# A two-layer perceiver: one copy of the mask from DRAM, and layer 1's mask written as seeds and full-row matmuls

### What is the reference?

```python
# layer 0
scores = einsum('bhnd,bhtd->bhnt', q, k) * scale + attention_mask[:, None]
out = einsum('bhnt,bhtd->bhnd', softmax(scores), v) @ Wo.T + bo
# then self-attention of the 64 rows with rotary positions, and a feed-forward of 16 blocks, 4 of them chosen by a router
# layer 1
attn = where(causal_mask, -inf, einsum('bhqd,bhkd->bhqk', qh, kh) * scale)
out = einsum('bhqk,bhkd->bhqd', softmax(attn), vh) @ Wo.T + bo
# then an RWKV-7 scan over the 64 rows (r, w, k, v, a, b from x), group norm, gate,
# and a gated feed-forward with ternary weights: round(w / mean|w|) clipped to -1..1
```

### Which lines change?

The mask of layer 0 is loaded into 64 partitions and GpSimd copies it to the other 64; the bf16 table is split in two transfers, the first behind the first piece of context, and three instead of five mask pieces go ahead of the key stores. In layer 1, ScalarE writes four mask tiles of each chunk into PSUM, from a uint8 table that a new transfer brings, and the other three come by full-row matmuls against a table of halves. GpSimd, in place of ScalarE, expands the mask of layer 1, and makes the ternary weights in place of VectorE. Layer 1's keys are projected ahead of all but one unit of values, and fewer units are projected ahead of its attention. The combining matmuls of the heads are spread over the last chunks, and the scan's carry steps have one matmul outside their loop.

```diff
+N_CB = _lay([("ident", 128), ("rep", 128), ("neg", 128), ("half", 128), ("spread", 3 * PAIRS * QK)], CB)
...
+        seed1 = sb("seed1", [128, BCH * BANK, N], u8)
...
-                if k < ACH and (L == 0 or u % 3 < 2):
+                if k < ACH and (L == 0 or u != 2):
...
-        MASKS_FIRST, MASKS_LATER = 5, [3, 6]
+        MASKS_FIRST, MASKS_LATER = 3, [1, 3, 5, 7]
+        def carry_bank(c):
+            return (bank[c % 6][:, 0:128] if c % 6 < 2 else wide[c // 2 - 1][:, 512 * (c % 2):512 * (c % 2) + 128])
...
             sp.dma_start(w[:, 0:W_EARLY], w_d[:, 0:W_EARLY]).then_inc(ld_first, 16)
             sp.dma_start(cols[:, :], cols_d).then_inc(ld_first, 16)
             sp.dma_start(cf[:, 0:128], cf_d[:, 0:128]).then_inc(ld_first, 16)
-            for i in range(4):
+            load_ctx(0)
+            sp.dma_start(cb[:, 0:512], cb_d[:, 0:512]).then_inc(ld_bf, 16)
+            for i in range(1, 4):
                 load_ctx(i)
-            sp.dma_start(cb[:, :], cb_d).then_inc(ld_bf, 16)
+            sp.dma_start(cb[:, CB["spread"]], cb_d[:, CB["spread"]]).then_inc(ld_spread, 16)
             sp.dma_start(cf[:, 128:N_CF], cf_d[:, 128:N_CF]).then_inc(ld_tables, 16)
             def load_mask(piece):
                 a, b = BW * piece, BW * (piece + 1)
-                for half in range(2):
-                    sp.dma_start(mask[64 * half:64 * half + 64, a:b], mask0_d[:, a:b]).then_inc(ld_mask[piece], 16)
+                sp.dma_start(mask[0:64, a:b], mask0_d[:, a:b]).then_inc(ld_mask[piece], 16)
             def load_keys(L, p, piece, mid=False):
...
-                    if L == 1 and i == 3:
-                        sp.wait_ge(x_ready, 1)
-                        for half in range(2):
-                            sp.dma_start(mask_lo[64 * half:64 * half + 64, 0:T // 2].bitcast(i32),
-                                         mask1_d).then_inc(ld_mask1, 16)
...
+                        sp.dma_start(seed1[:, :, :].rearrange("p t n -> p (t n)"), mask1T_d).then_inc(ld_seed1, 16)
+                if L == 0:
+                    sp.wait_ge(a_maxed, ACH * PAIRS)
+                    for half in range(2):
+                        sp.dma_start(mask[64 * half:64 * half + 64, T - T // 4:T].bitcast(i32), mask1_d).then_inc(ld_mask1, 16)
...
+            def double_mask(j):
+                for c in range(*MASK_GROUPS[j]):
+                    pool.wait_ge(ld_mask[c], 16)
+                    pool.tensor_copy(mask[UPPER, BW * c:BW * (c + 1)], mask[0:64, BW * c:BW * (c + 1)]).then_inc(m_doubled, 1)
+                    pool.wait_ge(m_doubled, c + 1)
+            double_mask(0)
+            double_mask(1)
+                if j + 2 < len(MASK_GROUPS):
+                    double_mask(j + 2)
...
+            pool.wait_ge(ld_mask1, 32)
+            for c in range(BCH):
+                pool.wait_ge(b_scored, BCH * (PAIRS - 1) + c + 1)
+                pool.tensor_scalar(mask_hm[:, BW * c:BW * (c + 1)], mask[:, T - T // 4:T].bitcast(u8)[:, BW * c:BW * (c + 1)],
+                                   -BIG, None, ALU.mult).then_inc(m1_ready, 1)
-            pair_values(1, range(PAIRS))
+            pair_values(1, range(2))
+            pool.wait_ge(once("w_inv"), 1)
+            for i, name in enumerate(("gate", "up", "down")):
+                link("pool", pool, pool.tensor_scalar(wtmp[:, 0, :], W(name), winv[:, i:i + 1], 0.5, ALU.mult, ALU.is_gt))
+                link("pool", pool, pool.tensor_scalar(wtmp[:, 1, :], W(name), winv[:, i:i + 1], -0.5, ALU.mult, ALU.is_lt))
+                pool.tensor_tensor(wq[:, i, :], wtmp[:, 0, :], wtmp[:, 1, :], ALU.subtract).then_inc(once("ternary"), 1)
+                pool.wait_ge(once("ternary"), i + 1)
+            pair_values(1, range(2, PAIRS))
...
-                more(L, ACH if L == 0 else 2)
+                more(L, ACH if L == 0 else 1)
-                more(L, UNITS - BEFORE_A - upto[0] if L == 0 else 0)
+                more(L, UNITS - BEFORE_A - upto[0] if L == 0 else 1)
...
+                    u = wide[n % 2][:, 128 * i:128 * i + 128]
+                    t = slice(BW * c + 128 * i, BW * c + 128 * i + 128)
-                        u = wide[n % 2][:, 128 * i:128 * i + 128]
-                        mm(u, mask_hm[:, BW * c + 128 * i:BW * c + 128 * i + 128], constb("rep"), start=False, stop=False)
+                        mm(u, mask_hm[:, t], constb("rep"), start=False, stop=False)
+                    else:
+                        mm(u, mask_hm[:, t], constb("half"), start=False, stop=(i == BT - 1))
-                g = PAIRS * L + p
-                n = BCH * g + c
-                if L == 0:
-                    pe.wait_ge(seeded, n + 1)
-                    for i in range(BANK):
-                        last = tile_keys(L, p, c, i, start=False, stop=True, seeded_bank=True)
-                else:
-                    for i in range(BANK):
-                        tile_keys(L, p, c, i, start=(i == 0), stop=False)
-                    for j in range(BANK):
-                        for i, half in ((j, 0), (j + BANK, 64)):
-                            if i < BT:
-                                t = slice(128 * (BT * c + i), 128 * (BT * c + i) + 128)
-                                last = mm(wide[n % 2][:, 128 * i:128 * i + 128], mask_hm[half:half + 64, t],
-                                          constb("rep")[half:half + 64, :], start=False,
-                                          stop=(i in (BANK - 1, BT - 1)))
+                n = BCH * (PAIRS * L + p) + c
+                pe.wait_ge(seeded, n + 1)
+                for i in range(BANK):
+                    last = tile_keys(L, p, c, i, start=False, stop=True, seeded_bank=True)
-            def prime():
-                pe.wait_ge(evac["act"], UNITS)
+            def prime(L):
+                e, n = evac_count(L, UNITS - 1)
+                pe.wait_ge(evac[e], n)
...
+                        if p + 1 == PAIRS and c >= 3:
+                            combine(L, range(4 * (c - 3), min(4 * (c - 2), H - 2)))
-                            combine(L, range(0, H - 2))
-                pe.wait_ge(o_saved, PAIRS * L + heads[-1] // 2 + 1)
+                pe.wait_ge(o_saved, PAIRS * L + (PAIRS if H - 1 in heads else PAIRS - 1))
...
-            more(1, 5)
+            more(1, 3)
-            more(1, 1)
-            more(1, 3)
+            more(1, 2)
-            more(1, 3)
+            more(1, 2)
...
-            for c in range(SEGS - 1):
-                u = bank[c % 2][:, 0:128]
-                if c >= 2:
-                    pe.wait_ge(once("carry"), c - 1)
-                last = mm(u, bdU[:, c, :], ident, start=True, stop=(c == 0))
-                if c:
-                    pe.wait_ge(once("carry"), c)
-                    last = mm(u, bdP[:, c - 1, :], carryT[:, c - 1, :], start=False, stop=True)
-                last.then_inc(once("carried"), 1)
+            mm(carry_bank(0), bdU[:, 0, :], ident, start=True, stop=True).then_inc(once("carried"), 1)
+            pe.wait_ge(once("along"), len(ORDER))
+            for c in range(1, 6):
+                mm(carry_bank(c), bdU[:, c, :], ident, start=True, stop=False)
+            for c in range(1, SEGS - 1):
+                pe.wait_ge(once("carry"), c)
+                mm(carry_bank(c), bdP[:, c - 1, :], carryT[:, c - 1, :], start=False,
+                   stop=True).then_inc(once("carried"), 1)
+                if c == 1:
+                    mm(carry_bank(6), bdU[:, 6, :], ident, start=True, stop=False)
...
-                for c in range(*MASK_GROUPS[j]):
-                    act.wait_ge(ld_mask[c], 32)
+                act.wait_ge(m_doubled, MASK_GROUPS[j][1])
-            def seed(n):
-                if n < BCH * PAIRS:
+            def seed(L, n):
+                if n < BCH * PAIRS * (L + 1):
-                    if n >= 2:
+                    if n >= BCH * PAIRS * L + 2:
+                    held = (seed0, seed1)[L][:, BANK * c:BANK * c + BANK, :]
-                      seed0[:, BANK * c:BANK * c + BANK, :].unsqueeze(2).broadcast_to([128, BANK, 2, N]),
-                      ACT.Copy).then_inc(seeded, 1)
+                      held.unsqueeze(2).broadcast_to([128, BANK, 2, N]), ACT.Copy,
+                      scale=1.0 if L == 0 else -BIG).then_inc(seeded, 1)
-                if L == 0:
-                    act.wait_ge(primed, 1)
-                    act.wait_ge(ld_seed, 16)
-                    for n in range(2):
-                        seed(n)
+                act.wait_ge(primed, L + 1)
+                act.wait_ge((ld_seed, ld_seed1)[L], 16)
+                for n in range(2):
+                    seed(L, BCH * PAIRS * L + n)
-                    if L == 0:
-                        seed(n + 2)
+                    seed(L, n + 2)
...
+            act.wait_ge(ld_rest, 32)
+            for i, name in enumerate(("gate", "up", "down")):
+                last = A(wq[:, i, :], W(name), ACT.Abs, accum_out=wabs[:, i:i + 1])
+            last.then_inc(once("w_abs"), 1)
```

(56 more changed lines are left out.)

### Where does the old version spend its time?

The page is one execution under the profiler, slowest core; times in us unless marked ns, Lnnn a source line. Parts: engine busy times, 40 slices in busy tenths (PEclk is TensorE's granted clock), DMA queues, the critical chain, the costliest instruction groups (busy, mean ns, idle before and its releaser), DMA issues.

```text
span 411.3 us, 9706 instructions
## 1 busy us (share of the span) xinstructions
PE 323.0 (79%) x3911; PEld 224.0 (54%) x3911; DVE 251.5 (61%) x822; ACT 195.5 (48%) x272; POOL 43.8 (11%) x48
## 2 busy tenths in 40 slices
PE   3578978999999999887776988999999994705521
PEld 1235836777777778545462555666666763304400
DVE  5178287787887744342339576787777304796266
ACT  2147617788788886268850224445545640200000
POOL 5006350000000100000001000000001000200200
PEclk9999978999999999579997579999999995675555
DMA  7999799555253002524359215234530000000000
GB/s 254 335 310 306 242 259 261 117 106 108 67 120 69 3 2 71 145 67 138 115 146 198 54 26 119 59 89 94 119 71 2 2 3 0 1 0 2 0 0 3
DMA packets 19244, 41.94 MB, mean 102 GB/s; under 512 B 2688, under 2 KB 13696, under 8 KB 19072
## 3 DMA queue, kind: packets, MB, share of 16 engines
q1 hardware_dynamic: 19200, 41.33, 38.5%
HBM read 31.65 MB, written 9.67 MB: 100 GB/s over the span
## 4 chain that ended last, share of the span: by engine, by line
PE 60%; DVE 17%; DMA 9%; issue 5%; ACT 4%; SPq 3%; POOL 1%; DVEq 0%; POOLq 0%; ACTq 0%
PE outb L726 13%; PE bank L644 11%; PE wide L661 9%; DMA keys<-key_parts 4%; PE wide L702 4%; PE wide L563 3%; PE wide L566 3%; DVE junk L1139 3%; DMA cb<-in_tables_bf 3%; PE wide L684 2%; PE wide L685 2%; PE wide L581 2%; SPq L404 2%; DMA key_parts<-keys 1%; PE wide L885 1%
## 5 line engine op out<-in xcount | busy, mean ns | idle before, releaser
L1004 ACT ACTIVATE probs<-wide 128x896 f32<-128x896 f32 x112 | 102.0, 913 | 87.7 <-PE wide L702 67.4
L661 PE MATMUL wide<-qstack,keys 99*128 99x128 bf16 x784 | 95.2, 225 | 0.0
L644 PE MATMUL bank<-keys,qstack 96*128 96x448 bf16 x224 | 84.9, 380 | 12.1 <-DVE cmax L1139 9.0
L1139 DVE CUSTOM_DVE_ANT_0 junk<-bank,mask 128x448 bf16<-128x448 f32 x112 | 66.5, 623 | 19.3 <-PE bank L644 17.6
L1139 DVE CUSTOM_DVE_ANT_0 junk<-bank,mask_hm 128x448 bf16<-128x448 f32 x112 | 65.6, 622 | 17.5 <-PE bank L644 16.6
L661 PEld LDWEIGHTS wide<-qstack,keys 99*128 99x128 bf16 x784 | 65.5, 100 | 18.2 <-issue 4.5
L726 PE MATMUL outb<-probs,vpair 128*18 128x128 f32 x1568 | 62.1, 282 | 0.9 <-ACT probs L1004 0.8
L726 PEld LDWEIGHTS outb<-probs,vpair 128*18 128x18 f32 x1568 | 44.5, 100 | 8.8 <-issue 1.9
L644 PEld LDWEIGHTS bank<-keys,qstack 96*128 96x128 bf16 x224 | 22.1, 99 | 34.8 <-DVE cmax L1139 19.9
L990 ACT ACTIVATE wide<-seed 128x512 f32<-128x512 f32 x56 | 33.6, 601 | 6.9 <-PE wide L711 5.2
L505 POOL COPY vpair<-values 128x784 f32<-128x784 f32 x16 | 13.5, 841 | 183.3 <-PE outb L726 169.1
(11 more groups left out here) (268 smaller groups left out, 376.3 us busy)
## 6 DMA issues: line engine op xcount, KB each, us to landing
key_parts<-kparts SPq DMA_DIRECT2D x14, 336.0 KB, 2.9
keys<-key_parts SPq DMA_DIRECT2D x14, 336.0 KB, 4.6
keys<-key_parts SPq DMA_DIRECT2D x16, 252.0 KB, 3.9
mask<-in_mask SPq DMA_DIRECT2D x14, 224.0 KB, 12.4
keys<-key_parts SPq DMA_DIRECT2D x14, 224.0 KB, 5.0
ctxT<-in_ctxT SPq DMA_DIRECT2D x3, 896.0 KB, 8.1
key_parts<-keys SPq DMA_DIRECT2D x8, 336.0 KB, 4.3
keys<-key_parts SPq DMA_DIRECT2D x16, 168.0 KB, 3.9
```

Of the source, the lines that this page charges most:

```text
L644: mm(bank[a % 2][:, 0:AW], qstack[0:QK, p, :], keys[kb][0:QK, a * AW:(a + 1) * AW], start=True, stop=True).then_inc(a_scored, 1)
L661: return mm(wide[n % 2][:, 128 * i:128 * i + 128], keys[g % KEY_BUFS][0:QKM, t], qstack[0:QKM, p, :], start=start, stop=stop, skip_group_c ...
L1004: A(probs[n % PROB_BUFS][:, :], wide[n % 2][:, 0:BW], ACT.Exp).then_inc(exped, 1)
L1139: V.tensor_tensor_reduce(out=junk[:, a % 2, :], in0=bank[a % 2][:, 0:AW], in1=m[:, a * AW:(a + 1) * AW], scale=1.0, scalar=-3e38, op0=ALU. ...
```

### What were the times without the change?

| what | value |
|---|---|
| median of three runs | 413.28 us |
| the profiled execution | 413.03 us, span 411.3 us |
| busy: TensorE, VectorE, ScalarE, GpSimd | 323.0, 251.5, 195.5, 43.8 us |
| share of the chain that ended last: TensorE, VectorE, DMA, ScalarE | 60%, 17%, 9%, 4% |
| start up to the first weighing | 0 to 74 us; DMA moves 297 GB/s at a busy share of 1.01 from 16 to 43 us |
| pass B of layer 0 | to 162 us |
| self-attention, feed-forward, layer 1's queries | 162 to 221 us |
| attention of layer 1 | 221 to 338 us, granted clock 0.50 from 221.0 to 234.8 us and 1.00 from 261 us |
| the rest (scan, feed-forward) | 338 to 411 us, granted clock 0.62 and then 0.50 |
| one carry step of the scan | 1.28 us, 0.63 of it two matmuls of line 900 |

### What happened to the run time?

Change in run time: -5.9%.

| | before | after |
|---|---|---|
| median | 411.49 us (4 runs, 409.61 to 413.78) | 387.57 us (4 runs, 384.87 to 389.27) |
| ratio | | 0.941, 95% interval 0.9327 to 0.9493 |
| the profiled execution's span | 411.3 us | 385.6 us |

The kernel is 23.9 us faster.

What follows compares the result with a forecast made beforehand. TensorE was taken to set the pace in layer 1's attention. Savings of 8 us there, 6 between the layers, 4 at the start and 3 more sum to 21 off 413.3; 19 taken for overlap, giving 394 us, range 384 to 404.

Steps and rivals of the forecast that it cites:

- The pace of a chunk: Layer 1's attention: three full-row mask matmuls cut TensorE's time, ScalarE carries 1.51 us; 1.6 us a chunk, 8 us saved.
- the step that named ScalarE: Between the layers: four mask copies leave ScalarE, five projection units move into the first maximum pass; 6 us counted.
- The start: Start: bf16 table's first 512 columns go ahead of most context, mask crosses DMA once, 1.6 MB less; 4 us counted.
- The tail and the combining: Six later carry steps lose matmuls and combines are done ahead of the last weighing; 3 us together.
- The way to a slower kernel: Between layers clock falls to 0.5, mask copies delay scores; ScalarE 1.9 us a chunk; about 420 us; over 1% slower 0.04.
- the theory that its own trace refuted: Half-row mask experiment's rival: half-clock stretches of 221 to 258 us return, pass B 103 us, kernel about 400 us.

### Why the time fell, and where the prediction was right and wrong

**The main cause is the mask of layer 1 in pass B.** TensorE is the busiest engine there (24.42 of 25.0 us before), and seven half-row matmuls gave way to three full-row ones plus a ScalarE write that lies beside TensorE's work. The pace went from 1.81 to 1.67 us a chunk; with the half-row matmuls put back alone it is 1.81 again, pass B of layer 1 takes 96.9 us in place of 90.4, and the kernel takes 400.43 us in place of 387.57. That is the only single undoing whose interval lies clear of the changed kernel's.

**The pace of a chunk: right.** The prediction took 0.14 us off each of 56 chunks, 8 us; the traces show 25.32 - 23.42 us over 14 chunks, 0.136 us each. It named 1.74 and 1.6 us where the mean over all chunks of two pairs is 1.81 and 1.67, as it left out the turns between pairs (inside a pair, two chunks took 3.47 us before). The 1.55 us that it gave TensorE is a slip, as 1.74 less 0.32 plus three times 0.06 is 1.60; the sum used 1.6. ScalarE at 1.51 us a chunk (909 + 601 ns) became a close second and not the limit.

**The ternary weights: not counted at all.** The sum had no term for moving them from VectorE to GpSimd. With them put back on VectorE alone the kernel takes 393.65 us, 6.1 us more (3.5 over its three quicker runs), and pass B of layer 1 takes 94.5 us in place of 90.4: about 4 us are shown where these instructions stand. That the forecast of 394 us missed by about as much is chance, as other terms missed too. A maximum takes VectorE 0.7 us (0.62 and 0.08) and only two score banks lie between it and TensorE, so three instructions in a row (0.48, 0.48 and 0.69 us) hold TensorE back: by 1.23 us before the change, at 253.6 us, and by up to 1.70 us with them put back, where TensorE's waits for maxima add up to 5.1 us from 224 to 310 us, in place of 2.0 us. TensorE's clock paid too, though not each time: behind the wait of 1.70 us it stayed full. These are stages of the kernel before, with one of the three weights at 252.6 us (length, busy time of TensorE, weight loads, VectorE, ScalarE and GpSimd, granted clock, DMA share, GB/s):

```profile
252.00:255.00 3.00, 1.76 (x21) 0.95 (x19) 2.97 (x10) 0.92 (x1) 0.00 (x0) 1.00 0.19 32
255.00:258.00 3.00, 3.00 (x41) 1.95 (x40) 0.85 (x4) 0.92 (x1) 0.00 (x0) 0.51 0.59 140
```

TensorE was busy for 1.76 of 3 us and then ran at 0.51, near 1.2 GHz, for 3 us. On GpSimd the same work takes 2.00, 2.00 and 1.27 us a weight, and nothing waits for it. The Trainium skill, page "GPSIMD Engine Reference", section "Engine selection", advises against GpSimd for elementwise work, as about two times slower with two inputs and roughly at line rate with one. Here the two-input step took 1.27 against 0.69 us, which agrees, and the one-input step 2.00 against 0.48 us, which does not; the slower engine was the better place all the same, as it was idle.

**Between the layers: the step that named ScalarE failed.** The prediction counted 6 us from two things, four mask copies leaving ScalarE and five projection units moving into the first maximum pass. With the copies back on ScalarE alone the kernel takes 386.21 us, and with the units in their old places as well 391.90 us, the same as with the old places alone (391.88). So the units gave 4.3 us and the copies none: ScalarE was busy for 24.0 of 30 us, and that share was read as a limit without asking what waited for it. Of the 10.5 us that the two traces differ there, about 4.6 go with a half-clock stretch in the self-attention of the execution profiled before; the kernel with the old order in that part ran it at full clock and took 3.6 us more between the layers than the changed one, so that stretch is not put down to the units or copies.

**The start: the step failed.** The prediction counted 4 us, and 4.15 us were there at layer 0's first weighing, but only 0.5 us at its third. The keys of pair 2 are issued behind a 2.5 MB transfer of later weights, and TensorE waited 3.2 us for them, where it had waited 1.1 us. That transfer was issued 3 us earlier than before (at 49.13 in place of 52.13 us), but the wait ended only 2.1 us earlier, and behind it TensorE's granted clock was 0.52 up to the third weighing, where it had been 1.00, which took another 1.6 us. With it moved behind the keys of pair 3, the wait is gone, the third weighing comes 3.1 us earlier, and the kernel takes 382.63 us. What failed is the step from bytes saved and an earlier first result to an earlier end: a later transfer, and the half clock behind the wait for it, set the pace next. The Trainium skill, page "DMA: Bandwidth & Descriptors", section "Two DMAs through the same engine are not ordered", says that descriptors start in order within a queue of a DMA engine; the wait, and its end when the order was turned, agree with that.

**The tail and the combining: the term was too large.** The prediction counted 3 us for matmuls taken out of the scan's carry steps and for heads combined ahead of the last weighing. The part behind the last weighing fell from 73.1 to 71.0 us, and layer 0's end didn't move. But with layer 1's half-row matmuls put back alone, which leaves the tail as changed, that part takes 73.1 us again. The stretch with the carry steps, in the kernel before, in that run and in the changed kernel:

```profile
371.36:384.40 13.04, 9.40 (x40) 8.76 (x40) 6.47 (x13) 0.00 (x0) 0.00 (x0) 0.50 0.01 1
```

```profile
356.22:368.86 12.64, 9.98 (x40) 9.05 (x40) 6.47 (x13) 0.00 (x0) 0.00 (x0) 0.50 0.01 1
```

```profile
347.27:358.75 11.48, 8.40 (x40) 7.49 (x40) 6.48 (x13) 0.00 (x0) 0.00 (x0) 0.65 0.00 0
```

At the same half clock the new carry steps save 0.4 us (1.18 us a step in place of 1.28); the other 1.2 us go with a granted clock of 0.65 in place of 0.50. What raised the clock there stays open, and no run took the tail's edits alone.

**The way to a slower kernel** (a clock fallen between the layers, ScalarE's two writes pacing each chunk at 1.9 us) did not come: 1.67 us a chunk, and full clock from 162.5 to 176 us. The half clock ahead of layer 1's first weighing stands in both kernels: 0.50 from 221.0 to 234.8 us before, a mean of 0.72 from 212 to 224.2 us after.

Undone one at a time, layer 1's mask by ScalarE's writes and full-row matmuls, the ternary weights on GpSimd and the new order of the units cost 12.9, 6.1 and 4.3 us, 23.3 next to the 23.9 us won. That they fit so well is chance: the first is uncertain by some 3 us and holds the 2.1 us of the tail's clock, and the intervals of the other two touch the changed kernel's. By the traces, the mask (6.5 us) and the ternary weights (4.1) make 10.6 of the 13.0 us by which pass B of layer 1 fell, and the units (3.6) and the half-clock stretch (4.6) make 8.2 of the 10.5 us between the layers; the rest is put down to nothing.

That the time fell into the range is partly luck: the 4 us of the start and most of the 3 us of the tail were not there, and the ternary weights and the half-clock stretch of the kernel before, which stood in no term, made up for them.

### What carries over to other kernels?

Where one engine feeds another through two buffers, a block of unrelated work on the feeder was paid by the other engine as a stall, and here at times by some microseconds of half clock behind it; such work did better on an idle engine, even one up to four times slower at it. A busy share says that an engine is loaded, not that something waits for it: look for the wait before counting its relief. When an early stage is shortened, look at which transfer stands next in the queue, and read an experiment by the stretch that it edits: one total here matched the theory that its own trace refuted. Before an edit is credited with a shorter stretch, compare the granted clock in both.

### What was not expected of the hardware?

- GpSimd took 2.00 us for a two-step one-input instruction on 512 fp32 columns (VectorE 0.48 us) and 2.46 us to expand 896 bytes a row to bf16, but 0.93 us to copy 896 fp32 columns over 64 partitions.
- ScalarE's write of 512 columns took 601 ns from fp32 and from bytes alike.
- The granted clock before fell to 0.51 behind a stretch in which TensorE was busy for 1.76 of 3 us; behind a similar block, with the ternary weights put back on VectorE in the changed kernel and TensorE busy for 1.62 of 3 us, it stayed at 1.00.
- The same changed carry steps of the scan took 1.18 us each in one execution, at a granted clock of 0.50, and 0.87 us in another, at a mean of 0.65 over the stretch around them.
